# Local attention in squares of 64 queries of two heads, with sums accumulated by ScalarE's exponential

**Profile.** One profiled execution on the slowest core, in us unless ns is written; L12 is line 12 of the kernel. 1 busy time (PEld: TensorE's weight loads), 2 busy tenths in 40 slices (PEclk: granted clock), 3 DMA queues, 4 the chain that ended last, 5 costly groups with the idle time before them and its releaser, 6 DMA issues.

```text
span 924.3 us, 12871 instructions
## 1 busy us (share of the span) xinstructions
PE 705.6 (76%) x4605; PEld 600.1 (65%) x4605; DVE 510.8 (55%) x1326; ACT 374.5 (41%) x841; POOL 342.7 (37%) x323
## 2 busy tenths in 40 slices
PE   5795498648997763575998289789988677998876
PEld 4584488535964663454997169568877555787864
DVE  6875211357646232462333776786676368766646
ACT  2551356216522220222222166365554246655533
POOL 5102765271006573037453703355253006352301
PEclk9997699968978997587999689799899879998998
DMA  5120696500003573006976102000000000000000
GB/s 206 46 64 6 214 337 220 176 27 1 1 1 125 167 216 103 1 11 220 305 244 204 40 0 72 0 1 1 1 1 1 1 1 0 2 1 1 2 0 23
DMA packets 47049, 70.38 MB, mean 76 GB/s; under 512 B 4380, under 2 KB 34666, under 8 KB 46730
## 3 DMA queue, kind: packets, MB, share of 16 engines
q0 software_dynamic: 13344, 44.05, 14.2%
q1 hardware_dynamic: 33642, 25.50, 8.7%
HBM read 57.61 MB, written 11.93 MB: 75 GB/s over the span
## 4 chain that ended last, share of the span: by engine, by line
PE 26%; DVE 13%; issue 8%; POOL 6%; ACT 4%; DMA 4%; SPq 0%; DVEq 0%; POOLq 0%
PE ps L913 4%; PE ps L484 3%; PE ps L749 3%; PE ps L943 2%; PE ps L485 2%; PE ps L486 2%; DVE nb L2056 2%; POOL yg L1425 2%; PE ps L567 2%; PE ps L926 1%; DMA xsl<-xs_rows 1%; POOL rn L1457 1%; DMA y_rows<-ysb 1%; PE ps L766 1%; PE ps L912 1%
## 5 line engine op out<-in xcount | busy, mean ns | idle before, releaser
L1352 POOL TENSOR_TENSOR rstd<-ve,mhalf 128x4 f32<-128x4 f32 x20 | 20.5, 1026 | 267.2 <-DVE ve L1517 267.2
L1400 POOL DMA_INDIRECT wring<-in_w,widx x96 | 91.3, 951 | 58.9 <-PE ps L766 39.8
L1281 ACT ACTIVATE p<-ps,nb,rq 128x192 f32<-128x192 f32 (+1 forms) x128 | 62.6, 495 | 82.6 <-DVE nb L2056 77.4
L1457 POOL TENSOR_TENSOR rn<-ssq,mhalf 128x16 f32<-128x16 f32 x16 | 46.5, 2908 | 128.7 <-DVE ssq L2040 128.7
L766 PE MATMUL ps<-wring,prod 128*128 128x128 f32 (+1 forms) x484 | 69.8, 284 | 3.7 <-DVE prod L1908 1.9
L1908 DVE TENSOR_TENSOR prod<-gate,ps 128x384 f32<-128x384 f32 (+2 forms) x48 | 23.7, 494 | 80.3 <-ACT gate L1195 80.1
L766 PEld LDWEIGHTS ps<-wring,prod 128*128 128x128 f32 (+1 forms) x484 | 62.2, 198 | 5.9 <-DVE prod L1908 3.8
L567 PE MATMUL ps<-v_bd,pT 128*128 128x144 f32 x480 | 63.9, 289 | 1.6 <-ACT pT L1078 1.6
L567 PEld LDWEIGHTS ps<-v_bd,pT 128*128 128x128 f32 x480 | 61.2, 193 | 2.3 <-ACT pT L1078 2.3
L2054 DVE TENSOR_REDUCE mx<-ps 128x2 f32<-128x384 f32 (+1 forms) x64 | 33.5, 523 | 52.9 <-PE ps L913 52.4
L913 PE MATMUL ps<-kT,qT 128*128 128x192 f32 (+1 forms) x256 | 62.7, 351 | 0.0
(11 more groups left out here) (296 smaller groups left out, 1836.2 us busy)
## 6 DMA issues: line engine op xcount, KB each, us to landing
xsl<-xs_rows SPq DMA_DIRECT2D x20, 256.0 KB, 5.3
y_rows<-ysb SPq DMA_DIRECT2D x20, 256.0 KB, 3.5
xs_rows<-xsl SPq DMA_DIRECT2D x8, 256.0 KB, 3.5
w_raw<-in_w SPq DMA_DIRECT2D x2, 832.0 KB, 6.3
wring<-in_w,widx POOLq DMA_INDIRECT x96, 5.4
w_raw<-in_w SPq DMA_DIRECT2D x2, 768.0 KB, 4.7
ctx_rep<-in_ctx_rep SPq DMA_DIRECT2D x1, 1280.0 KB, 8.1
aw<-in_aw SPq DMA_DIRECT2D x1, 1024.0 KB, 10.0
```

Of the source, the lines that this page charges most:

```text
L1281: last = act.activation(p3[:, q % 2, hh, 2 * P - w:2 * P], bank[q % 2][:, hh * 192:hh * 192 + w], ACT.Exp, bias=nb3[:, t % 2, h:h + 1], sc ...
L1400: pool.indirect_dma_start(w_slot(m, n)[:, 0:WIDTH[m]], None, w, bass.IndirectOffsetOnAxis(widx[:, b, j:j + 1], 0)).then_inc(s_w[n % RING[m ...
L1457: last = pool.tensor_tensor(rn[:, t % 2, :], ssq[:, t % 2, :], mhalf[:, 0:2 * LH], ALU.pow)
```

**Timings so far.**

| | us |
|---|---|
| the profiled execution, own time | 926.13 |
| its span | 924.3 |
| busy in the span: PE, PEld, DVE, ACT, POOL | 705.6, 600.1, 510.8, 374.5, 342.7 |
| 600 to 650 us: busy PE, PEld, DVE, ACT, POOL | 43.42, 36.88, 39.82, 31.66, 24.67 |
| 600 to 650 us, and 650 to 700 us: granted clock of TensorE | 1.00, 0.86 |

**Reference program.**

```python
WINDOW, HEADS, DIM_HEAD, QK_SCALE = 64, 8, 64, 8.0
qkv = shift_token(x) @ wqkv                        # 128 -> 3 x 512
q, k = l2norm(q) * q_scale, l2norm(k) * k_scale    # per head
q, k = rotary_xpos(q, k)
# windows of 64 queries; each sees its own 64 keys and the 64 before them
sim  = einsum('bhwid,bhwjd->bhwij', q * QK_SCALE, look_around(k))
sim  = where((i < j) | (i > j + WINDOW) | (j == -1), -big, sim)
out  = einsum('bhwij,bhwjd->bhwid', softmax(sim), look_around(v))
x    = x + out @ wo
h    = layernorm(shift_token(x)) @ w1 + b1
a, g = split(h)
x    = x + (a * gelu(g)) @ w2 + b2
```

**Modification.** A tile is now two steps of four squares. A square is 128 rows by 128 keys: the rows are the 64 queries of one window for each of two heads, the columns the 128 keys that this window sees. For this qT is laid out by window with zeros in the other head's half, the even window's keys are the previous half tile and its own, and v of the even window is read from a buffer (v_mix) that two DMAs per tile copy from two tiles of v. The mask is one matmul per step over all four squares. The query's inverse norm is applied by GpSimd together with the key's, the factor 8 lies in the rotation's table, the maximum is written negated and used as it is, and ScalarE's exponential has no scale; it still accumulates the sums. The probabilities are divided by their sums on VectorE before they are turned. Products with v have v as the stationary side, so that the output comes turned; ScalarE copies its useful quarters out and it is multiplied with full float32 output weights, with no turn and no halves. In the feed-forward network the second product is also plain float32, gives rows of tokens and takes the bias from a matmul with a row of ones, so the split, the last turn and a pass on VectorE are gone. The masks are built earlier, in the first expert layer.

```diff
+            for k in range(DEPTH):
...
+                    sp.wait_ge(s["v3_ready"], n + 1)
+                    if t >= 4:
+                        sp.wait_ge(s["pv3_ps"], 2 * (n - 4) + 2)
+                    sp.dma_start(v_mix[0:WIN, t % 4, :], v_all[0:WIN, t, :]).then_inc(s_vm[t % 4], 16)
+                    if (t + 1) % HT:
+                        if t >= 3:
+                            sp.wait_ge(s["pv3_ps"], 2 * (n - 3) + 2)
+                        sp.dma_start(v_mix[WIN:P, (t + 1) % 4, :], v_all[WIN:P, t, :]).then_inc(s_vm[(t + 1) % 4], 16)
...
+
+                pe.wait_ge(s["prod_ready"], n + 1)
+                if c == 0:
+                    pe.matmul(bank[4 + b], ones3[:, :], b2row[:, layer, :].unsqueeze(1).to_broadcast([1, HT, P]),
+                              start=True, stop=False)
+                for k in range(HT):
+                    last = pe.matmul(bank[4 + b][:, k * P:(k + 1) * P], prod[:, n % 3, k * P:(k + 1) * P],
+                                     wf[:, layer, INNER + c * P:INNER + (c + 1) * P],
+                                     start=False, stop=(c == CH3 - 1 and k == HT - 1))
+                last.then_inc(s["out_ps"], 1)
...
+                def sim(u):
+                    t, pairs = divmod(u, 2)
+                    first = t % HT == 0
+                    if pairs == 0:
...
+                    if u >= 2:
+                        pe.wait_ge(s["p3_ready"], u0 + u - 1)
+                    dst = bank[u % 2]
+                    pe.matmul(dst, ident_b[:, :], mask[:, int(first), :].unsqueeze(1).to_broadcast([P, 2, 4 * WIN]),
+                              start=True, stop=False)
+                    for k in range(4):
+                        pair, w = 2 * pairs + k // 2, k % 2
+                        q = qT[:, t % 2, pair, w, :]
+                        if w == 1:
+                            last = pe.matmul(dst[:, k * P:(k + 1) * P], q, kT[:, pair, 2 * t:2 * t + 4:3, :],
+                                             start=False, stop=(k == 3))
+                        elif first:
+                            pe.matmul(dst[:, k * P:k * P + WIN], q, kT[:, pair, 2 * t, :], start=False, stop=False)
+                        else:
+                            pe.matmul(dst[:, k * P:(k + 1) * P], q, kT[:, pair, 2 * t:2 * t + 2, :], start=False, stop=False)
                     last.then_inc(s["sim_ps"], 1)
...
+                def turn_p(u):
+                    pe.wait_ge(s["pn_ready"], u0 + u + 1)
+                    if u >= 2:
+                        pe.wait_ge(s["pT3_odd" if u % 2 else "pT3_even"], (u0 + u) // 2)
+                    for k in range(4):
+                        last = pe.transpose(bank[2 + u % 2][:, k * P:(k + 1) * P], p3[:, u % 2, k, :], ident)
...
+                def pv(u):
...
+                        pe.wait_ge(s["v3_ready"], n0 + t + 1)
+                        pe.wait_ge(s_vm[t % 4], mix_count[n0 + t])
...
+                    else:
+                        pe.wait_ge(s["oT3_ready"], u0 + u)
+                    for k in range(4):
+                        pair, w = 2 * pairs + k // 2, k % 2
+                        v = (v_all[:, t, :] if w else v_mix[:, t % 4, :])[:, pair * P:(pair + 1) * P]
+                        last = pe.matmul(bank[4][:, k * P:(k + 1) * P], v, pT3[:, u % 2, k, :], start=True, stop=True)
...
-                        cc = slice(c * P, (c + 1) * P)
-                        last = three(bank[7][:, 0:P], o_hi[:, t % 2, cc], o_lo[:, t % 2, cc],
-                                     *w3_parts(layer, 3 * INNER + c * P, P), start=(c == 0), stop=(c == 3))
+                        last = pe.matmul(bank[7][:, 0:P], oT3[:, t % 2, c, :, :].rearrange("p w n -> p (w n)"),
+                                         wf[:, layer, c * P:(c + 1) * P], start=(c == 0), stop=(c == 3))
...
+                for u in range(2 * NT):
+                    t, odd = divmod(u, 2)
+                    if u + 1 < 2 * NT:
+                        sim(u + 1)
+                    if not odd and t + 2 < NT:
+                        proj(t + 2, 2)
+                    if u >= 1:
+                        pv(u - 1)
+                    if odd and t > 0:
+                        out3(t - 1)
+                    if not odd and 0 < t < NT - 1:
+                        turn_qk(t + 1, 0)
+                    turn_p(u)
+                    if not odd:
...
+                    if u == 11:
...
+                def exps(u):
+                    act.wait_ge(s["nb_ready"], u0 + u + 1)
+                    if u >= 2:
+                        act.wait_ge(s["pT3_ps"], u0 + u - 1)
+                    for k in range(4):
+                        last = act.activation(p3[:, u % 2, k, :], bank[u % 2][:, k * P:(k + 1) * P],
+                                              ACT.Exp, bias=nb3[:, u % 2, k:k + 1], accum_out=sum3[:, u % 2, k:k + 1])
...
+                def take_o(u):
+                    t, pairs = divmod(u, 2)
+                    act.wait_ge(s["pv3_ps"], u0 + u + 1)
                     if t >= 2:
                         act.wait_ge(s["o3_out"], n0 + t - 1)
-                    act.activation(o_hi[:, t % 2, :], bank[5], ACT.Copy).then_inc(s["ohi_ready"], 1)
+                    o = bank[4].rearrange("p (k n) -> p k n", k=4)
+                    dst = oT3[:, t % 2, 2 * pairs:2 * pairs + 2, :, :].rearrange("p c w n -> p (c w) n")
+                    act.activation(dst[0:LD], o[0:LD, :, 0:WIN], ACT.Copy)
+                    act.activation(dst[LD:P], o[LD:P, :, WIN:P], ACT.Copy).then_inc(s["oT3_ready"], 1)
...
+                    if t > 0:
                         pool.wait_ge(s["kr_ready"], n + 1)
                         if t >= 2:
                             pool.wait_ge(s["qkT_ps"], 2 * n - 2)
...
-                    pool.tensor_tensor(k, k, rn[:, t % 2, LH:2 * LH].unsqueeze(2).to_broadcast([P, LH, LD]), ALU.mult)\
+                        pool.tensor_tensor(qk[:, t % 2, :, :], r1[:, :, :], r2[:, :, :], ALU.add).then_inc(s["qk_sum"], 1)
+                    pool.wait_ge(s["ssq_ready"], n + 1)
+                    pool.tensor_tensor(rn[:, t % 2, :], ssq[:, t % 2, :], mhalf[:, 0:2 * LH], ALU.pow).then_inc(s["pool_rn"], 1)
+                    if t == 0:
+                        pool.wait_ge(s["first_sum"], layer + 1)
+                    else:
+                        pool.wait_ge(s["qk_sum"], (NT - 1) * layer + t)
+                    pool.wait_ge(s["pool_rn"], n + 1)
+                    both = qk[:, t % 2, :, :].rearrange("p w (h d) -> p (w h) d", h=LH)
+                    pool.tensor_tensor(both, both, rn[:, t % 2, :].unsqueeze(2).to_broadcast([P, 2 * LH, LD]), ALU.mult)\
                         .then_inc(s["qk_ready"], 1)
...
-                dve.tensor_tensor(x_tiles(b), x_tiles(b), bank[2 + b], ALU.add).then_inc(s["x_added"], 1)
+                dve.wait_ge(s["out_ps"], B * CH3 * layer + CH3 * (b + 1))
+                dve.tensor_tensor(x_tiles(b), x_tiles(b), bank[4 + b], ALU.add).then_inc(s["x_added"], 1)
...
+                                                        scalar=QK_SCALE if k < 2 else 1.0,
...
+                def maximum(u):
+                    dve.wait_ge(s["sim_ps"], u0 + u + 1)
+                    dve.tensor_reduce(nb3[:, u % 2, :], bank[u % 2].rearrange("p (k n) -> p k n", k=4), AX.X, ALU.max,
+                                      negate=True).then_inc(s["nb_ready"], 1)
+
+                def normalise(u):
+                    p = p3[:, u % 2, :, :]
+                    dve.wait_ge(s["p3_ready"], u0 + u + 1)
+                    then(dve.reciprocal(rs3[:, u % 2, :], sum3[:, u % 2, :]))
+                    dve.tensor_tensor(p, p, rs3[:, u % 2, :].unsqueeze(2).to_broadcast([P, 4, P]), ALU.mult)\
+                        .then_inc(s["pn_ready"], 1)
+
+                def take_p(u):
+                    dve.wait_ge(s["pT3_ps"], u0 + u + 1)
+                    if u >= 2:
+                        dve.wait_ge(s["pv3_ps"], u0 + u - 1)
+                    dve.tensor_copy(pT3[:, 0, :, :].rearrange("p k n -> p (k n)"), bank[2]).then_inc(s["pT3_even"], 1)
...
+                for u in range(2 * NT):
+                    t, odd = divmod(u, 2)
+                    if not odd and t + 2 < NT:
                         norms(t + 2)
-                        rotate(t + 2, 1)
-                    if pair == 3 and t > 0:
-                        out_lo(t - 1)
-                    if q == 4 * (NT - 2) and layer == 0:
+                    if u + 1 < 2 * NT:
+                        maximum(u + 1)
+                    if not odd:
+                        if t + 2 < NT:
+                            rotate(t + 2, 1)
+                        take_p(u)
+                    else:
+                        if t + 3 < NT:
+                            rotate(t + 3, 0)
+                        if t > 0:
+                            add(t - 1)
+                    if u + 1 < 2 * NT:
+                        normalise(u + 1)
```

More of the change, by code:

```diff
@@ L36 @@
 WSPAN = 3 * 1088
-UB = 4
 EX = (8, 16, 7)
```

(80 more changed lines are left out.)

322 lines of the change are left out of this document (93 added, 229 removed).

**Estimate beforehand.** TensorE was taken to bound the old tile and ScalarE to lead the new one. Loop 48 us and tails 11 us off, starts 4 us longer: 55 us off, 864 us, range 843 to 888 us.

**After the run.** The edit saved 3.7% of the run time.

The changed kernel takes 885.75 us (median of four runs, 883.97 to 893.03) against 920.7 us for the kernel before, measured again beside it: a ratio of 0.963, 95% interval 0.9558 to 0.9703. That is 35 us less, inside the range of 843 to 888 us, close to its upper end. The profiled execution has a span of 884.5 us, 39.8 less than the span before; this is more than 35 because the profiled execution of the kernel before (926.13 us) lay above its median.

What follows compares the result with a forecast made beforehand.

Steps and rivals of the forecast that it cites:

- Step 1: Eight-tile loop of the two local layers, before the change: TensorE's work, near 13.9 of 15.0 us, sets most of a tile.
- Step 2: Same loop after the change: TensorE falls to about 9.4 us a tile and stops being the bound.
- Step 3: Same loop after: ScalarE leads with about 10.1 us a tile, 4.4 of exponentials and 5.7 of copies.
- Step 4: Same loop after: VectorE's chain and GpSimd's scaling make a tile 12 us, not 10.1; 3 us less, times 16, 48 us.
- The slow side of the forecast: Division in a pipeline one step ahead, GpSimd delaying VectorE: step 7.7 us instead of 6, time 922 us; slower 0.03.
- Step 5: Layer tails lose division, turn, split and final turn, 11 us over both; layer starts lengthen 4 us from scaling q.

**Why the prediction was right, and where it was wrong.**

The forecast was 864 us, 55 less than before. The kernel got faster by 35 us, to 885.75 (ratio 0.963, interval 0.9558 to 0.9703), inside the range of 843 to 888. Direction and tile period were right; the reason given for the old period, the engine said to lead afterwards, and the size of the tail were wrong. That the total lies in the range is in part luck: attention gave more than was forecast, the tails took time where a gain was forecast, and the two misses have opposite signs.

**The main cause.** The old tile of 15.03 us was held by a loop of hand-overs, not by TensorE's work. GpSimd's sum of the rotation (2.37 us) kept VectorE from finishing a product of 128x2 values, which took 1.45 us instead of 0.16; the exponentials and the low half of the output waited behind it, TensorE waited for that half, and the loop closed through the next projection, its sum of squares and GpSimd's power of 2.91 us. With that one product left out of the old kernel the time fell by 26 us (899.06 against 925.37, ratio 0.9719), the tile to 13.85 us with TensorE busy for 13.62, and the lower clock of the later tiles was gone. In the trace the two loops became 24 us shorter, 13 of them waiting and 11 shorter TensorE work at the higher clock. The change gets rid of this loop and, beyond it, takes TensorE's work from 14.1 to 9.35 us a tile, and the tile to 11.29 us at full clock. Dropping the product isn't what it rests on: with such a product put back into the changed kernel, it was delayed once in 32 times, a tile at full clock grew by 0.2 us, and the time was 884.11 us. Whether the new order or the halved number of steps keeps it out of the delay wasn't separated. The Trainium skill, "SBUF — State Buffer", section "SBUF: two separate sides", says that a VectorE instruction with two SBUF inputs and a GpSimd instruction that reads SBUF exclude each other for a whole instruction; the trace agrees, since all 16 long products of the kernel before ended within 0.03 us of the end of a GpSimd instruction, and in the kernel without the product a maximum that reads a bank of TensorE's ran at its usual 0.56 us inside GpSimd's sum.

**Step 1, "TensorE sets most of the old tile": wrong.** It was busy for 14.1 of 15.04 us, and I took busy for limiting. With one of the two products with v left out of the old kernel, TensorE had 1.8 us less to do per tile and the tile at full clock stayed at 15.03 us; the kernel took 928.87 us against 924.64. Only with the delayed product gone as well did that relief pay: 890.37 us, 9 less than without the product alone. TensorE was the second limit, 1.2 us behind the first.

**Step 2, TensorE falls to 9.4 us a tile: right in the number.** The trace has 9.35. Of the terms, the turns took 0.44 us a step (forecast 0.5), the products with v 0.9 (1.0) and the scores 1.3 (1.2). That TensorE would stop being the bound did not come true.

**Step 3, ScalarE leads with 10.1 us: wrong.** It is busy for 8.25 us: an exponential of 128 columns with its accumulator read comes every 0.35 us, not 0.55, since the two records of a pair overlap (0.37 and 0.20 us). That is 2.8 us a tile instead of 4.4; the copies, forecast at 5.7, take about 5.4. The limiting chain of a tile runs through TensorE for about 7.2 us and through ScalarE for about 4.0, and TensorE, busy 9.35 of 11.29 us, is still the busiest. With the products with v done twice, all of their 1.79 us came out in the tile, which went from 11.29 to 13.06 us, and the time rose to 905.58.

**Step 4, 12 us a tile: right in size, for another reason.** Tiles take 11.3 us at full clock and 12.9 at 0.87, where TensorE's records are longer. GpSimd does lengthen VectorE's division, to 1.03 us on the mean from 0.69, but the division isn't on the chain of the tile followed here. Attention as a whole gave 50 us, where the loop less the starts was forecast to give 44. The slow side of the forecast has a slip in its sum: a step of 7.7 us instead of 6 adds 3.4 us to each of 16 tiles, which from 864 us gives 918, not 922.

**Step 5, tails 11 us shorter, starts 4 us longer: wrong in sign for the tails.** This is where the missing time went. The two traces differ by 39.8 us where 55 was forecast, and the two stretches from the last normalisation of a layer to the next layer and to the end are 10.0 us longer instead of shorter. The forecast counted the division, the turn, the split and the final turn that go, and not what TensorE takes over on an engine that hardly pauses there: eight float32 records of 0.11 us for each hidden block instead of three of 0.23, and a bias matmul of 1.05 us at full clock and 2.0 at half, twice a layer. With the bias matmul left out, the two stretches were 8.5 us shorter and the time 880.23 us. About half of the 10.0 us goes with the clock: the same feed-forward network, in the changed kernel with a product put back in attention, took 5.0 us more than in the kernel before at nearly the same granted clock (0.82 against 0.84), and in the changed kernel itself another 5.0 at 0.71. With the old feed-forward network put back the time was 878.77 us and the stretches were 4.9 us shorter, which is no more than the same code differs by between kernels. Why the clock was lower, and which part of that the bias causes, wasn't separated. The starts were longer, as forecast: from the first to the second copy of keys a layer took 4.6 and 2.0 us more, with GpSimd's sum, power and scaling (2.37, 2.88 and 1.90 us) one behind the other in it. These 6.5 us, where 4 were forecast, are counted under attention.

**What to carry to other kernels.**

An engine that is busy 94% of a tile need not set it: look for an instruction that takes many times its shortest duration, and at what runs beside it. Here a tiny VectorE operation with both inputs in SBUF, held by GpSimd's long instruction, cost 26 of 925 us, the lower clock that went with it included. Folding it into its neighbour took the cost away, and in the changed kernel, where such an operation ends ahead of that instruction, it cost little. When the tail of a stage is rebuilt, count what is moved onto TensorE as carefully as what the others lose.

**What the runs showed that I had not expected.**

The granted clock is part of the outcome. In the old kernel with the delayed product left out, with TensorE busy for 13.62 of 13.85 us a tile, it stayed at 1.00 from the second tile of the loops on; in the changed kernel, with 9.35 of 11.29, it fell to a mean of 0.87 in about every second tile, a mix of 2.4 and 1.2 GHz that cost 1.6 us each time. In the old kernel with one product with v left out it was 0.80 or 0.81 in four tiles instead of two, and the time rose by 4 us though there was less to do. No run sets the clock by itself, so these are observations side by side.

A float32 matmul that works on a single row (1x512 columns) is not cheap for that: 1.05 us at full clock and 2.0 at half, where the four 128x128 products of a hidden block together take 0.89 and 2.0.
